# Delta preparation as eleven unrolled slots: convolution taps on ScalarE and VectorE, the long filter in 32x32 tiles, a 16x16 solve

## The edit

The loop becomes eleven slots written out. In slot t, sequence t is projected, convolved and normed; sequence t-1 is scaled, gets its attention products, masks and long filter; t-2 is solved; t-3 gets its inverse put together and stored. The convolutions leave TensorE: it does the plain projections, ScalarE writes the last tap from PSUM, VectorE adds the three others. All 31 filter taps go to TensorE as 32x32 diagonal tiles, four taps ("lanes") times four heads side by side; ScalarE copies the four lanes out and a product with stacked identities adds them. The solve does the two 16x16 diagonal blocks of each chunk in 15 steps, and two sets of 32x32 products give the corner of the inverse. The solved blocks go through DRAM a second time. v is written straight into its final place, V, with 32 columns of zeros ahead of each sequence.

```diff
-PE_TAPS = 15
+LANES = 4
+LANE_TAPS = (LONG + LANES - 1) // LANES
+HC = CS // 2
+PAIR = CS * CS + CS
+VROW = DH + S
...
-        umat, rcols, rmat = (sb(n, [D, CS, CS]) for n in ("umat", "rcols", "rmat"))
-        DVE_TAPS = LONG - PE_TAPS
+        umat, rcols = sb("umat", [D, PAIR]), sb("rcols", [D, PAIR])
+        prod = sb("prod", [D, 2, (HC - 1) * (HC - 1)])
+        corner = sb("corner", [D, 2, NC_, CS])
+        flipped, blocks = sb("flipped", [D, NC_, CS]), sb("blocks", [D, NC_, CS])
+        lanes = sb("lanes", [D, LANES, T])
+        p_z = [ps(f"p_z{e}", [D, S]) for e in range(2)]
+        p_f = ps("p_f", [D, LANES, T])
...
+            def masked_out(b):
...
+            for t in range(SLOTS_):
+                if real(t - 1):
+                    masked_out(t - 1)
+                if real(t - 2):
+                    solved_out(t - 2)
+                if real(t - 1):
+                    masked_in(t - 1)
+                if real(t - 3):
+                    inverse_out(t - 3)
+                if real(t - 2):
+                    solved_in(t - 2)
...
+            def project(b, p):
+                if p == 0 and b:
+                    pe.wait_ge(s_ln, 2 * b)
+                    if b >= 2:
+                        pe.wait_ge(s_long, 2 * (b - 2) + 1)
+                if p == 1 and b:
+                    pe.wait_ge(s_ln, 2 * b - 1)
+                    if b >= 4:
+                        pe.wait_ge(s_inverse, 2 * (b - 3))
+                if p == 2:
+                    pe.wait_ge(s_conv, conv_done(b, 1))
+                for h in range(HALVES):
+                    mm = nc.tensor.matmul(p_z[(0, 1, 1)[p]][:, h * T:(h + 1) * T], wproj[:, p, :], seq_cols(X, b, h * T, T),
+                                          start=True, stop=True)
+                mm.then_inc(s_proj, 1)
...
+            def fir(b, h):
+                pe.wait_ge(s_silu, 3 * (b + 1))
+                if h == 0 and b:
+                    pe.wait_ge(s_lanes, LANES * 2 * b)
+                if h == 1 or b == B - 1:
+                    pe.wait_ge(s_masked, 8 * (b + 1))
+                if h == 1:
+                    pe.wait_ge(s_lanes, LANES * (2 * b + 1))
+                for t in range(LANE_TAPS):
+                    for lane in range(LANES):
+                        j = lane * LANE_TAPS + t
+                        if j < LONG:
+                            lo = b * VROW + DH + h * T - (LONG - 1) + j
+                            for g, r in enumerate(heads):
+                                mm = nc.tensor.matmul(p_f[heads[lane], g, :], diag[r, j, :], V[r, lo:lo + T],
+                                                      start=(t == 0), stop=(t == LANE_TAPS - 1 or j == LONG - 1))
+                mm.then_inc(s_fir, 1)
...
+            def join(b, h):
...
+                for g, r in enumerate(heads):
+                    mm = nc.tensor.matmul(p_z[0][r, 0:T], stack[:, :], lanes[:, g, :], start=True, stop=True)
+                mm.then_inc(s_joined, 1)
...
+            def first_product(b):
+                for n in range(NC_):
+                    for r in heads:
+                        mm = nc.tensor.matmul(p_z[1][r, n * CS:(n + 1) * CS], corner[r, b % 2, n, :], flipped[r, n, :],
+                                              start=True, stop=True)
+                mm.then_inc(s_half, 1)
+            def second_product(b):
+                for n in range(NC_):
+                    for r in heads:
+                        mm = nc.tensor.matmul(p_z[1][r, n * CS:(n + 1) * CS], flipped[r, n, :], blocks[r, n, :],
+                                              start=True, stop=True)
+                    if n % (NC_ // 2) == NC_ // 2 - 1:
+                        mm.then_inc(s_outer, 1)
...
+            for t in range(SLOTS_):
+                if real(t):
+                    project(t, 0)
+                    project(t, 1)
+                if real(t - 2):
+                    join(t - 2, 1)
+                if t == 1:
+                    pe.wait_ge(s_ready, 3)
+                if real(t - 1):
+                    if t == B:
+                        attention(t - 1)
+                    fir(t - 1, 0)
+                if real(t):
+                    project(t, 2)
+                    project_beta(t)
+                if real(t - 1) and t < B:
+                    attention(t - 1)
+                if real(t):
+                    norms(t, 0)
+                    norms(t, 1)
+                if real(t - 3):
+                    first_product(t - 3)
+                if real(t - 1):
+                    join(t - 1, 0)
+                    fir(t - 1, 1)
+                if real(t - 3):
+                    second_product(t - 3)
...
+            def first_tap(b, p):
+                act.wait_ge(s_proj, 4 * b + p + 1)
+                if b and p == 0:
+                    act.wait_ge(s_qn, b)
+                if b and p == 1:
+                    act.wait_ge(s_kn, b)
+                nc.scalar.activation(conv_target(b, p), p_z[(0, 1, 1)[p]][:, :], ACT.Copy,
+                                     scale=taps[:, p, CONV - 1:CONV]).then_inc(s_first, 1)
...
+            def lanes_kept(b, h):
+                act.wait_ge(s_fir, 2 * b + h + 1)
+                if b or h:
+                    act.wait_ge(s_joined, 2 * b + h)
+                for g in range(LANES):
+                    nc.scalar.copy(lanes[:, g, :], p_f[:, g, :]).then_inc(s_lanes, 1)
...
+            def corners(b):
+                act.wait_ge(s_masked, 8 * (b + 1))
+                if b >= 2:
+                    act.wait_ge(s_half, b - 1)
+                for h in range(H):
+                    r = slice(h * CS, h * CS + HC)
+                    nc.scalar.copy(corner[r, b % 2, :, HC:CS], upper[r, :, HC:CS]).then_inc(s_corner, 1)
...
+            for t in range(SLOTS_):
+                if real(t):
+                    first_tap(t, 0)
+                    first_tap(t, 1)
+                if real(t - 2):
+                    long_out(t - 2, 1)
+                if real(t):
+                    silu(t, 0)
+                    squared(t, 0)
+                if real(t - 1):
+                    lanes_kept(t - 1, 0)
+                if real(t):
+                    first_tap(t, 2)
+                    silu(t, 1)
+                    squared(t, 1)
+                    silu(t, 2)
+                    gate(t)
+                if real(t):
+                    rsqrt(t)
+                if real(t - 3):
+                    halves_kept(t - 3)
+                if real(t - 1):
+                    corners(t - 1)
+                if real(t - 1):
+                    long_out(t - 1, 0)
+                    lanes_kept(t - 1, 1)
...
+            def tap(b, p, j):
+                if j == 1:
+                    dve.wait_ge(s_first, 3 * b + p + 1)
+                else:
+                    dve.wait_ge(s_conv, 9 * b + (2 * (j - 2) + p + 1 if p < 2 else 6 + j - 1))
+                y, z = conv_target(b, p), p_z[(0, 1, 1)[p]]
+                nc.vector.scalar_tensor_tensor(out=y[:, j:S], in0=z[:, 0:S - j], scalar=taps[:, p, CONV - 1 - j:CONV - j],
+                                               in1=y[:, j:S], op0=ALU.mult, op1=ALU.add).then_inc(s_conv, 1)
...
-                for n, j in enumerate(range(CS - 2, -1, -1)):
-                    m = CS - 1 - j
-                    p = prod[:, 0:m * m].rearrange("p (i l) -> p i l", l=m)
+                if b:
+                    dve.wait_ge(s_sout, 16 * b)
+                for n, j in enumerate(range(HC - 2, -1, -1)):
+                    m = HC - 1 - j
+                    p = prod[:, :, 0:m * m].rearrange("p k (i l) -> p k i l", l=m)
-                    nc.vector.tensor_tensor(p, umat[:, j, j + 1:CS].unsqueeze(1).broadcast_to([D, m, m]),
-                                            rcols[:, j + 1:CS, j + 1:CS], ALU.mult).then_inc(s_solve, 1)
+                    nc.vector.tensor_tensor(p, two(umat)[:, :, j, j + 1:HC].unsqueeze(2).broadcast_to([D, 2, m, m]),
+                                            two(rcols)[:, :, j + 1:HC, j + 1:HC], ALU.mult).then_inc(s_solve, 1)
-                    nc.vector.tensor_reduce(rcols[:, j + 1:CS, j], p, AX.X, ALU.add, negate=True).then_inc(s_solve, 1)
...
+            def corrected(b):
+                for g in range(2):
+                    c = slice(g * NC_ // 2, (g + 1) * NC_ // 2)
+                    dve.wait_ge(s_outer, 2 * b + g + 1)
+                    nc.vector.tensor_tensor(blocks[:, c, :], blocks[:, c, :], chunked(p_z[1][:, g * T:(g + 1) * T]),
+                                            ALU.subtract).then_inc(s_inverse, 1)
+            for t in range(SLOTS_):
+                if real(t - 1):
+                    scaled(t - 1)
+                if real(t):
+                    for j in range(1, CONV):
+                        tap(t, 0, j)
+                        tap(t, 1, j)
+                if real(t - 3):
+                    unflipped(t - 3)
+                if real(t):
+                    for j in range(1, CONV):
```

(186 more changed lines are left out.)

146 lines of the change are left out of this document (76 added, 70 removed).

## What the kernel has to compute

```python
q = silu(dwconv(hs @ q_proj_w.T, q_conv_w))   # k and v alike; 4 taps, causal, per channel
beta = sigmoid(hs @ b_proj_w.T)
q, k = l2n(q), l2n(k)                         # per head of 32 channels, 4 heads
v, kb = v * beta, k * beta
A = where(strict_lo, kb @ k.T, 0)             # per chunk of 32 tokens, 32x32
Tinv = solve_triangular(eye + A, eye)         # lower, unit diagonal
u, w = Tinv @ v, Tinv @ kb                    # then the scan over the chunks
long_ = dwconv(v, fir_long_w)                 # 31 taps, on the v ahead of beta
```

## Where the time went without the edit

| | |
|---|---|
| time, median of 3 runs | 2701.24 us (2698.84 to 2701.7) |
| the profiled execution | 2696.36 us, span 2694.5 us |
| busy in the span | TensorE 79%, VectorE 53%, ScalarE 30%, GpSimd 24% |
| 1300 to 1400 us | TensorE 92.79 us busy, VectorE 95.58 us, ScalarE 24.47 us, granted clock 1.00 |
| 1500 to 1600 us | TensorE 91.52 us busy, VectorE 95.00 us, ScalarE 27.69 us, granted clock 0.95 |
| 64 records of 32x32 products, the scan's first, at 1778.63 us | 1.93 us in all |
| longest wait of VectorE, 1200 to 1790 us | for ScalarE's rk, 62.4 us in all, 5 times |

### One profiled run, no edit

One profiled execution on the slowest core, in us unless ns is written; L12 is line 12 of the kernel. 1 busy time (PEld: TensorE's weight loads), 2 busy tenths in 40 slices (PEclk: granted clock), 3 DMA queues, 4 the chain that ended last, 5 costly groups with the idle time before them and its releaser, 6 DMA issues. The chain is left out here.

```text
span 2694.5 us, 40524 instructions
## 1 busy us (share of the span) xinstructions
PE 2118.2 (79%) x14215; PEld 1113.7 (41%) x14232; DVE 1441.3 (53%) x2402; ACT 799.7 (30%) x1243; POOL 655.3 (24%) x418
## 2 busy tenths in 40 slices
PE   4887777699999999958999999447689873889910
PEld 1333222244444444414444444136465543568810
DVE  4888989501111110033699999957555435534434
ACT  4555555322222222242323222001123351212213
POOL 4888888400000000010000000001022300620055
PEclk7999998899999999979999999759888875899965
DMA  5555555300000000002033322236511020159932
GB/s 203 186 177 181 191 189 190 128 0 0 0 0 0 0 0 0 0 27 65 15 99 99 76 70 70 63 111 211 146 17 23 9 95 17 48 164 282 287 84 78
DMA packets 230408, 242.69 MB, mean 90 GB/s; under 512 B 113519, under 2 KB 182320, under 8 KB 230192
## 3 DMA queue, kind: packets, MB, share of 16 engines
q1 hardware_dynamic: 210210, 222.56, 27.4%
q0 software_dynamic: 5632, 12.59, 1.4%
q10 hardware_dynamic: 14478, 6.50, 0.8%
HBM read 177.64 MB, written 51.38 MB: 85 GB/s over the span
## 5 line engine op out<-in xcount | busy, mean ns | idle before, releaser
L408 POOL TENSOR_TENSOR read<-state,crow 128x1024 f32<-128x1024 f32 x128 | 300.6, 2352 | 69.7 <-DVE state L446 69.6
L691 DVE SCALAR_TENSOR_TENSOR X<-p_out,scales,X 128x512 f32 (+1 forms) x16 | 12.0, 750 | 492.6 <-PE p_out L637 492.6
L210 PE MATMUL p_y<-read,centre 128*128 128x512 f32 x512 | 250.7, 607 | 2.3 <-DVE inject L431 1.0
L812 PE MATMUL p_fir<-vs,diag 128*128 128x512 f32 x480 | 217.1, 611 | 44.4 <-DVE acc L1019 44.4
L629 PE MATMUL p_hid<-act,h 128*128 128x512 f32 x512 | 221.6, 594 | 7.5 <-DVE act L685 7.5
L629 PE MATMUL p_hid<-gate,h 128*128 128x512 f32 x512 | 221.0, 593 | 0.0
L321 ACT ACTIVATE decay<-dt,negA 128x512 f32<-128x512 f32 x256 | 175.3, 687 | 143.3 <-DVE state L446 143.0
L827 PE MATMUL p_zc<-X,wconv 128*128 (+1 forms) x384 | 168.4, 598 | 19.7 <-DVE wconv L947 19.4
L921 POOL MEMSET vs<- 128x64 f32 x1 | 0.2, 151 | 685.0 <-POOLq L475 685.0
L446 DVE TENSOR_TENSOR_SCAN state<-decay,state,inject 128x512 f32<-128x512 f32 x128 | 163.3, 1276 | 5.8
L812 PEld LDWEIGHTS p_fir<-vs,diag 128*128 128x128 f32 x480 | 93.2, 196 | 166.3 <-issue 116.8
(11 more groups left out here) (252 smaller groups left out, 3456.5 us busy)
## 6 DMA issues: line engine op xcount, KB each, us to landing
crow<-row_scratch SPq DMA_DIRECT2D x128, 512.0 KB, 3.8
wts<-in_experts SPq DMA_DIRECT2D x96, 384.0 KB, 4.2
scan_in<-record_scratch SPq DMA_DIRECT2D x32, 768.0 KB, 4.3
brow<-row_scratch SPq DMA_DIRECT2D x40, 512.0 KB, 5.0
record_scratch<-rec SPq DMA_DIRECT2D x8, 2560.0 KB, 11.8
slot_scratch<-zeros SPq DMA_DIRECT2D x12, 512.0 KB, 4.9
xin<-slot_scratch SPq DMA_DIRECT2D x96, 64.0 KB, 4.1
result_scratch<-ys ACTq DMA_DIRECT2D x96, 64.0 KB, 3.9
```

The source lines that it names most:

```text
L210: mm = nc.tensor.matmul(p_y[:, h, :], centre[:, :], read[:, k % READS, half[h]], start=False, stop=(n == NSTATE - 1))
L408: nc.gpsimd.tensor_tensor(read[:, k % READS, :], state[:, k % STATES, :], crow[:, k % CROWS, :], ALU.mult).then_inc(s_read, 1)
L812: mm = nc.tensor.matmul(p_fir[:, h, :], diag[:, j, :], vs[:, e, lo:lo + T], start=(j == 0), stop=(j == PE_TAPS - 1))
```

## Forecast, written ahead of the run

No engine fills a turn; a chain of about 48 us does. Eight turns, two shorter, a first of 27, two draining of 20 to 30 and 12 us of loads make about 440 us, 139 less: 2570 us, range 2490 to 2680.

## Timing with the edit

New time over old: 0.9887, so faster.

The changed kernel took 2667.57 us (2665.74 to 2672.5, 4 runs) against 2700.04 us before (4 runs; the median ahead of the prediction was of three): a ratio of 0.9887, with an interval from 0.9874 to 0.99. It is 32.5 us faster, a quarter of the 130 us that were forecast. The profiled execution took 2668.28 us, its span is 2666.5 us.

The account below looks back on a forecast made before the run.

Parts of the forecast that it names:

- the forecast's chain of a slot: Delta preparation, one turn: dependent work from scaling through taps, norms, products and filter's second half to next projection, about 48 us.
- The feared case: TensorE's long filter: only four row groups overlap, 56 us a sequence, turn about 87 us, about 2870 us; slower 0.13.
- The first failed step: Order of work in a turn: only the filter's second half is listed, after the join; the whole turn about 48 us.
- The sum: Delta preparation: a turn's serial work added up to about 48 us, with eight turns, draining and loads about 440 us.
- The second failed step: TensorE's work per sequence: three sets of small products at some 4 us each.

## Afterwards

### Why the prediction was right in direction and wrong in size

The main cause of the small gain: the change lightened every engine, but two things that the forecast's chain of a slot didn't hold gave most of it back. The long filter's first half stood behind a wait (42 us by reordering alone), and TensorE stopped for its instructions in the two sets of small products (78 us less with a quarter of their instructions). A full slot lasted 64 us where the forecast had 48, the preparation 550.2 us where it had 440, and the kernel gained 32.5 us instead of 130.

- **What bounds the kernel there.** The forecast said that TensorE and VectorE filled the preparation of 579 us side by side and that the change lightens both. That held. Per full slot VectorE had 31.5 us of work (34 forecast), ScalarE 26.5 us (28 forecast) and TensorE 45 us (about 38 forecast); the solve step cost 0.33 us, as estimated.
- **The filter in tiles.** The feared case was that only four row groups overlap, with 56 us a filter. It didn't come: a half of 248 records of 512 columns took 8.63 us, where one record after the other at 0.45 us would take 112 us, so by this estimate some thirteen ran at a time. Over the section a filter had 19.3 us of busy time, where 14 to 15 were estimated. The Trainium skill, page "TensorEngine Tiling (Array Packing)", section "Tiling Modes", says that 32x32 tiles work independently, up to sixteen; the trace agrees.
- **The first failed step: the chain.** The sum listed scaling, six taps, v projection and so on, with only the second half of the filter in it; the first half wasn't in it, as if it ran beside the taps. In the program it stands behind the join of the sequence before, the join writes the bank that the q taps still read, and so the filter waited for the taps and VectorE for the filter. The v taps started 27 us into a slot. With the filter put ahead of the join the kernel took 2636.11 us instead of 2667.57, and with ScalarE's lane copies moved up too, 2625.61 us: 42 us that were pure order, with the same work and with TensorE's waits for nothing shown ahead of products and join unchanged at 73 us. The wait could have been read in the code: ahead of the join of a sequence's second half stands a wait for the q taps of the sequence two ahead, a line that the cut diff above doesn't show.
- **The second failed step: the small products at some 4 us a set.** The forecast gave no working for the 4 us. A set is 128 matmuls, 256 records; at the 30 ns a record that the forecast took for the filter (64 of the scan's records in 1.93 us) it comes to 7.7 us, so 4 us was low by the forecast's own row. The 16 sets of the two products took 4.7 to 11.2 us, 7.2 us on average, with stops of TensorE in most of them: 73 us of waits for nothing shown lay ahead of the products and the join behind them. With as many columns streamed but a quarter of the matmuls and weight loads, the kernel took 2589.41 us, 78 us less, and those waits shrank to 8 us (that kernel takes the corner of the inverse from other chunks, so it prices the work and is no repair). So the products cost by their instructions, not by their columns.
- **What the waits are.** TensorE waited for its next instructions, and the changed kernel's trace shows it. From 1195 to 1750 us TensorE made 40 stops of 0.4 us or more for nothing shown. With its matmul records and weight loads counted off together in blocks of 256, 39 of the 40 fall on the same place of a block (in slot 5, 127 records and 129 loads lie between the stops that end at 1496.13 and 1502.54), and each of the 39 ends 1.2 to 1.6 us after a packet of 16 KB on the instruction queue has landed. In the run with a quarter of the product instructions, 6144 instructions fewer brought 24 such packets fewer, 256 to a packet. A dense set uses a block up soon: 128 records with their loads ran in 1.30 us, while in the last sets, where the engines had little else, blocks came 3.47 us apart, and in slot 4 two came 6.7 us apart. Why a block is late in one place and not in another stays open. The Trainium skill, page "Runtime: NRT & Kernel Launch", section "Instruction fetch mechanics", says that instructions come in blocks of 256 and that crossing a block is mostly hidden. The first agrees; the second doesn't for these dense series, with 73 us of waits. With the first product spread among filter taps the waits ahead of it and of the join fell from 51 to 26 us, but filter half and product together took 19 us and the kernel 2676.33 us, so nothing was won; why the mixture runs slowly isn't shown.
- **The sum otherwise.** With both causes taken away the kernel took 2544.74 us, a slot 44.9 us and the preparation 425.5 us, against 48 and 440 in the sum. The product sets took 2.7 us on average in that kernel, below the 4 us of the sum, so the rest of the sum was sound to within a few us a slot.

### What to carry to other kernels

When a pipeline is written out in slots, add up its chain with the engines' program order in it: here an instruction that waited for a bank held up everything behind it on TensorE's queue, and moving independent work ahead of it cost nothing and gave 31 us. Price long series of small matmuls by the instruction, weight loads included, not by columns: a product set of 512 instructions took 7.2 us on average here, and as many columns in 128 instructions 2.6 us. Fewer instructions with wider moving operands are then worth a change of layout. A wait that a profile gives to nothing can be the wait for the program itself: count the engine's instructions between such stops, and look at the instruction queue.

### What was not expected of the hardware

Waits cost a second time through TensorE's clock. The window of the join in the changed kernel's slot 5, behind 7.4 us of idle time (us, then busy us and instructions of PE, PEld, DVE, ACT, POOL, then granted clock, DMA share, GB/s):

```profile
1465.70:1467.60 1.90, 1.89 (x12) 0.24 (x13) 1.90 (x2) 0.00 (x0) 0.00 (x0) 0.50 0.04 9
```

and the same join in the run with the filter ahead of it, with TensorE busy all through:

```profile
1448.90:1450.00 1.10, 1.10 (x14) 0.26 (x9) 0.90 (x1) 0.00 (x0) 0.00 (x0) 1.00 0.00 0
```

At a granted clock of 0.50, the lower of the two levels (1.2 GHz), the eight records took 1.94 us; at 1.00, 2.4 GHz, 1.06 us. Over slots 3 to 6 the granted clock was 0.85 in the changed kernel, 0.90 with the quarter of the product instructions alone, and 0.98 in the run with both waits taken away. That may be a part of why the quarter saved 78 us where 60 were expected; it wasn't separated.
